# Six transformer layers joined without barriers, and another order inside an attention round

**Profile.** The page is one execution under the profiler, slowest core; times in us unless marked ns, Lnnn a source line. Parts: engine busy times, 40 slices in busy tenths (PEclk is TensorE's granted clock), DMA queues, the critical chain, the costliest instruction groups (busy, mean ns, idle before and its releaser), DMA issues.

```text
span 4898.4 us, 169315 instructions
## 1 busy us (share of the span) xinstructions
PE 4382.4 (89%) x68987; PEld 3042.4 (62%) x68987; DVE 3355.5 (69%) x6986; ACT 3403.0 (69%) x9956; POOL 2242.2 (46%) x1185
## 2 busy tenths in 40 slices
PE   6999987759999799998899988999889998899986
PEld 4888864436666566665566665666656666566664
DVE  5777776567777477774677756777557775577765
ACT  4666642338888388884688856888658886488872
POOL 0000000026666266662566635666346664366652
PEclk9999988879999899999999998999989999999998
DMA  1000000012222022221222211222112222022221
GB/s 55 1 2 2 1 19 0 0 30 65 69 70 68 29 62 70 64 71 36 59 69 65 72 45 50 67 68 71 54 34 70 71 65 70 23 71 66 69 66 49
DMA packets 167610, 243.73 MB, mean 50 GB/s; under 512 B 41180, under 2 KB 65440, under 8 KB 165664
## 3 DMA queue, kind: packets, MB, share of 16 engines
q1 hardware_dynamic: 166816, 232.71, 17.9%
HBM read 27.06 MB, written 4.19 MB: 6 GB/s over the span
## 4 chain that ended last, share of the span: by engine, by line
PE 42%; ACT 24%; issue 12%; DVE 3%; POOL 2%; ACTq 0%; DVEq 0%; DMA 0%; POOLq 0%; SPq 0%
PE ps L1016 13%; ACT arena L1262 11%; PE ps L1116 8%; PE ps L1082 8%; ACT arena L1246 4%; ACT arena L1225 3%; ACT arena L1287 3%; PE ps L1205 3%; PE ps L1190 3%; PE ps L1191 3%; PE ps L1079 2%; ACT arena L1274 1%; PE ps L1054 1%; PE ps L1126 1%; ACT XT L1281 1%
## 5 line engine op out<-in xcount | busy, mean ns | idle before, releaser
L1262 ACT ACTIVATE arena<-ps,arena 128x64 f32<-128x64 f32 x3072 | 1197.3, 418 | 256.1 <-DVE arena L1394 256.0
L1016 PE MATMUL ps<-Wqkv,XS 128*128 128x512 f32 x2304 | 1222.2, 633 | 70.0 <-ACT XT L1281 36.3
L949 POOL TENSOR_TENSOR arena<-arena 128x1024 f32<-128x1024 f32 x192 | 452.1, 2355 | 882.9 <-DVE arena L1357 882.9
L1262 ACT ACTIVATION_READ_ACCUMULATOR arena<-ps,arena 128x1 f32 x3072 | 673.3, 219 | 0.0
L937 POOL TENSOR_TENSOR arena<-arena,half 128x16 f32<-128x16 f32 x192 | 563.0, 2932 | 126.4 <-ACT arena L1262 112.4
L929 POOL TENSOR_TENSOR arena<-arena,half 128x16 f32<-128x16 f32 x192 | 556.7, 2899 | 75.5 <-DVE arena L1368 75.5
L1016 PEld LDWEIGHTS ps<-Wqkv,XS 128*128 128x128 f32 x2304 | 375.5, 195 | 289.2 <-issue 219.9
L1116 PEld LDWEIGHTS ps<-arena 64*64 64x64 f32 x24576 | 392.4, 136 | 212.4 <-issue 211.9
L1365 DVE TENSOR_REDUCE floored<-arena 128x16 f32<-128x1024 f32 x384 | 466.7, 1215 | 78.1 <-ACT arena L1225 77.8
L1116 PE MATMUL ps<-arena 64*64 64x32 f32 x24576 | 422.2, 221 | 73.7 <-issue 68.4
L1082 PEld LDWEIGHTS ps<-arena 64*32 64x32 f32 x24576 | 364.8, 107 | 181.2 <-issue 180.1
(11 more groups left out here) (182 smaller groups left out, 7943.0 us busy)
## 6 DMA issues: line engine op xcount, KB each, us to landing
arena<-arena SPq DMA_DIRECT2D x1152, 128.0 KB
arena<-arena SPq DMA_DIRECT2D x768, 64.0 KB, 2.1
Wqkv<-in_L_ffn_Wqkv SPq DMA_DIRECT2D x7, 1536.0 KB, 6.6
Wo<-in_L_ffn_Wo SPq DMA_DIRECT2D x7, 512.0 KB, 7.4
X<-in_L_attn_x SPq DMA_DIRECT2D x4, 512.0 KB, 6.1
out_x<-X SPq DMA_DIRECT2D x8, 256.0 KB, 2.3
out_x<-arena SPq DMA_DIRECT2D x8, 256.0 KB, 2.2
W<-in_L_ffn_W SPq DMA_DIRECT2D x6, 341.0 KB
```

The costliest lines, as they stand in the source:

```text
L949: nc.gpsimd.tensor_tensor(out=D_qk[:, 0, :], in0=D_t1[:, 0, :], in1=D_t2[:, 0, :], op=ALU.add).then_inc(d_q, 1)
L1016: return nc.tensor.matmul(ps[:, 2 * j + c, :], XS[:, n * P:n * P + P], Wqkv[:, at], start=True, stop=True)
L1262: ins = nc.scalar.activation(D_p[:, 64 * at:64 * at + 64], ps[:, 6 + e, 64 * c:64 * c + 64], ACT.Exp, bias=D_bias[:, at:at + 1], scale=D_r ...
```

**Timings so far.**

| what | before |
|---|---|
| median of 3 runs | 4904.38 us |
| the profiled execution: its time, its span | 4900.16 us, 4898.4 us |
| TensorE busy | 4382.4 us (89%) |
| VectorE, ScalarE, GpSimd busy | 3355.5, 3403.0, 2242.2 us |
| mean granted clock of TensorE | 0.956 of full speed |
| chain that ended last | PE 42%, ACT 24%, issue 12%, DVE 3%, POOL 2% |

**Computes.**

```python
# x: (4, 1024, 128); 16 heads of 64; windows of 32 tokens, each sees itself and the one before
x0 = x
for layer in range(6):
    x = shift_tokens(x)              # width 64..127 moved on by one token
    q, k, v = heads(x_shifted @ Wqkv)
    q, k = rotary(l2norm(q) * qs), rotary(l2norm(k) * ks)
    sim = mask(8.0 * q @ keys_of_two_windows.T)      # 32 x 64 per window and head
    x = x + (softmax(sim) @ values_of_two_windows) @ Wo
    y = shift_tokens(x)
    a, gate = split(layernorm(y) @ W1 + b1)          # 341 each
    x = x + (a * gelu(gate)) @ W2 + b2
```

**Change tried.** The twelve layer barriers are gone, and so are the turn of each tile into XT and the turn back: the residual is added into X in place, and DMAs copy groups of four tiles from X to XM (the same memory as XT, now by tokens) with the upper 64 columns one token on. Weights are loaded as soon as their last reader is done. The first feed-forward group starts inside the last attention round, and the first keys, queries and values of the next layer are made among the last groups. In a round both halves of the scores are adjacent on TensorE, P times V is cut in two around the second half of the query projection, and the second half of P is turned last; on VectorE the second bias follows the second maximum. The first and last rounds are written out. Attention's other functions keep their operations. The lines marked "..." are left out.

```diff
-        def layer_barrier(eng, l, half_of):
-            barrier(eng, 5 * (BEFORE + half_of) + 10 * l)
-            apart(eng)
...
+            def move(l, g):
+                sp.wait_ge(d_x1, T * l + GT * (g + 1))
+                apart(sp)
+                if g >= 2:
+                    sp.wait_ge(d_moved[g % 2], 24 * NG * l + 48 * (g // 2))
+                    apart(sp)
+                tiles = slice(GT * g, GT * g + GT)
+                last = GT - g % 2
+                load(XM[:, tiles, 0:64], X[:, tiles, 0:64], d_moved[g % 2])
+                load(XM[1:P, tiles, 64:P], X[0:P - 1, tiles, 64:P], d_moved[g % 2])
+                load(XM[0:1, GT * g + 1:GT * g + 1 + last, 64:P], X[P - 1:P, GT * g:GT * g + last, 64:P], d_moved[g % 2])
...
+                    next_window(l, k)
+                    if k + 1 < T:
+                        windows(l, k + 1)
+                    if k and k % GT == 0:
+                        move(l, k // GT - 1)
+                for k in range(T):
+                    step(k)
                 sp.wait_ge(d_vnext1, 16 * T * l + 16 * T)
+                sp.wait_ge(d_rope, 2 * l + 2)
                 load_attention(bass.ds((l + 1) % DEPTH, 1))
+                move(l, NG - 1)
+                sp.wait_ge(d_y, T * l + T)
+                apart(sp)
+                load_output(bass.ds((l + 1) % DEPTH, 1))
+                windows(l, T)
+                sp.wait_ge(e_y, NG * l + NG)
+                apart(sp)
+                load_hidden(bass.ds((l + 1) % DEPTH, 1))
...
+            def next_layer(l):
+                add_keys(l, T)
+                norm_keys(l, T)
+                add_queries(l, T)
+                norm_queries(l, T)
+                norm_keys(l, T + 1)
...
-                def turn_x(n):
-                    if not inside(n):
-                        return
-                    pe.wait_ge(d_x1, T * l + n + 1)
-                    apart(pe)
-                    nc.tensor.transpose(ps[:, 5, 0:P], D_x1[:, n % 2, :], ident[:, :]).then_inc(d_xT_ps, 1)
...
+                if c == 0 and n == T:
+                    pe.wait_ge(s_wload, 48 * l + 96)
+                    wait_from_one(pe, e_h, 3 * NG * l + 3 * NG - 4)
+                    wait_from_one(pe, e_xs, NG * l + 2)
...
+                    pe.wait_ge(d_pT, 2 * m - 1 + e)
+                else:
+                    pe.wait_ge(e_xs if e else e_x2, NG * l + 1)
...
-                    scores(k, 0)
-                    project_queries(k + 1, 0)
-                    scores(k, 1)
-                    project_queries(k + 1, 1)
-                    values(k - 1)
-                    turn_keys(k + 1)
-                    turn_p(k, 0)
-                    project_out(k - 1)
-                    project_keys(k + 2, 0)
-                    turn_x(k - 1)
-                    project_keys(k + 2, 1)
-                    project_values(k + 1, 0)
-                    turn_queries(k + 1)
-                    turn_p(k, 1)
-                    project_values(k + 1, 1)
...
+            with pe.Fori(0, DEPTH) as l:
+                def step(k):
+                    scores(l, k, 0)
+                    scores(l, k, 1)
+                    project_queries(l, k + 1, 0)
+                    if k:
+                        values(l, k - 1, (0,))
+                    project_queries(l, k + 1, 1)
+                    if k:
+                        values(l, k - 1, (1,))
+                    turn_keys(l, k + 1)
+                    turn_p(l, k, 0)
+                    if k:
+                        project_out(l, k - 1)
+                    if k + 2 < T:
+                        project_keys(l, k + 2, 0)
+                        project_keys(l, k + 2, 1)
+                    project_values(l, k + 1, 0)
+                    turn_queries(l, k + 1)
+                    project_values(l, k + 1, 1)
+                    turn_p(l, k, 1)
+                for k in range(T - 1):
+                    step(k)
+                scores(l, T - 1, 0)
+                scores(l, T - 1, 1)
+                values(l, T - 2)
+                group_back(l, 0)
+                turn_p(l, T - 1, 0)
+                project_out(l, T - 2)
+                hidden(l, 0, 0)
+                turn_p(l, T - 1, 1)
+                hidden(l, 0, 1)
+                values(l, T - 1)
+                hidden(l, 0, 2)
+                project_out(l, T - 1)
+                group_back(l, 1)
+                for g in range(NG - 2):
+                    hidden(l, g + 1, 0)
+                    if g:
+                        group_x(l, g - 1)
+                    hidden(l, g + 1, 1)
+                    group_back(l, g + 2)
+                    hidden(l, g + 1, 2)
+                    group_y(l, g)
+                project_keys(l, T, 0)
+                project_keys(l, T, 1)
+                hidden(l, NG - 1, 0)
+                group_x(l, NG - 3)
+                hidden(l, NG - 1, 1)
+                hidden(l, NG - 1, 2)
+                group_y(l, NG - 2)
+                project_queries(l, T, 0)
+                project_queries(l, T, 1)
+                group_x(l, NG - 2)
+                group_y(l, NG - 1)
+                project_values(l, T, 0)
+                project_values(l, T, 1)
+                group_x(l, NG - 1)
+                turn_keys(l, T)
+                project_keys(l, T + 1, 0)
+                project_keys(l, T + 1, 1)
+                turn_queries(l, T)
...
-                def group_turn(x):
-                    for j in range(GT):
-                        ins = nc.tensor.transpose(ps[:, 4, j * P:(j + 1) * P], x[:, j * P:(j + 1) * P], ident[:, :])
-                    ins.then_inc(e_xt_ps, 1)
...
-                def keep_x(n):
-                    if not inside(n):
-                        return
-                    act.wait_ge(d_xT_ps, T * l + n + 1)
-                    nc.scalar.copy(XT[0:64, n * P:n * P + P], ps[0:64, 5, 0:P])
-                    nc.scalar.copy(XT[64:128, n * P + 1:n * P + P + 1], ps[64:128, 5, 0:P]).then_inc(d_xT, 1)
...
-                    probabilities(k, 0)
-                    squares(0, k + 1, d_q_ps, d_sq_q)
-                    keep_out(k - 1)
-                    keep_keys(k + 1)
-                    probabilities(k, 1)
-                    squares(1, k + 2, d_k_ps, d_sq_k)
-                    keep_p(k, 0)
-                    keep_x(k - 1)
-                    keep_queries(k + 1)
-                    keep_p(k, 1)
-                    keep_values(k + 1)
...
+                    probabilities(l, k, 0)
+                    squares(l, 0, k + 1, d_q_ps, d_sq_q)
+                    if k:
+                        keep_out(l, k - 1)
+                    keep_keys(l, k + 1)
+                    probabilities(l, k, 1)
+                    if k + 2 < T:
+                        squares(l, 1, k + 2, d_k_ps, d_sq_k)
+                    keep_p(l, k, 0)
+                    keep_queries(l, k + 1)
+                    keep_p(l, k, 1)
+                    keep_values(l, k + 1)
...
-                    row_max(k, 0)
-                    bias(k, 0)
-                    row_max(k, 1)
-                    scale_keys(k + 1)
-                    inverse(k, 0)
-                    bias(k, 1)
-                    normalise(k, 0)
-                    rotate(0, k + 1, d_rot_q)
-                    residual(k - 1)
-                    squared_norm(0, k + 1, d_sq_q, d_ssq_q)
-                    inverse(k, 1)
-                    normalise(k, 1)
-                    squared_norm(1, k + 2, d_sq_k, d_ssq_k)
-                    rotate(1, k + 2, d_rot_k)
...
+            def residual(l, n):
+                dve.wait_ge(d_y, T * l + n + 1)
+                x = X[:, n:n + 1, :]
+                nc.vector.tensor_tensor(x, x, ps[:, None, 4, 0:P], ALU.add).then_inc(d_x1, 1)
...
+                    row_max(l, k, 0)
+                    bias(l, k, 0)
+                    row_max(l, k, 1)
+                    bias(l, k, 1)
+                    scale_keys(l, k + 1)
+                    inverse(l, k, 0)
...
+                statistics(l, 0)
+                row_max(l, T - 1, 0)
+                bias(l, T - 1, 0)
+                row_max(l, T - 1, 1)
+                bias(l, T - 1, 1)
+                centre(l, 0)
+                inverse(l, T - 1, 0)
+                normalise(l, T - 1, 0)
+                residual(l, T - 2)
+                statistics(l, 1)
+                inverse(l, T - 1, 1)
+                normalise(l, T - 1, 1)
+                centre(l, 1)
+                gated(l, 0, 0)
+                gated(l, 0, 1)
+                gated(l, 0, 2)
+                residual(l, T - 1)
+                statistics(l, 2)
+                for g in range(NG - 2):
+                    if g:
+                        group_out(l, g - 1)
+                    gated(l, g + 1, 0)
+                    centre(l, g + 2)
+                    gated(l, g + 1, 1)
+                    gated(l, g + 1, 2)
+                    if g + 3 < NG:
+                        statistics(l, g + 3)
```

(187 more changed lines are left out.)

776 lines of the change are left out of this document (290 added, 486 removed).

**Predicted.** TensorE was taken to set the pace in attention rounds. Rounds 14, groups 3.5 and joints 28 make 45.5 us a layer, 273 in six; with about 10 for the end, 4904 - 283 gives about 4620 us, range 4520 to 4710.

**Outcome.** Run time went down by 5.8%.

| | before | after |
|---|---|---|
| median, range | 4909.1 us, 4901.12 to 4923.74 | 4628.32 us, 4624.68 to 4631.98 |
| ratio to before, 95% interval | | 0.9425 [0.9399, 0.945] |
| span of the profiled execution | 4898.4 us | 4630.2 us |
| mean granted clock | 0.956 | 0.969 |

The account below looks back on a forecast made before the run.

Parts of the forecast that it names:

- What limits: In the attention rounds TensorE sets the pace, busy 95% at a granted clock of 1.00, ScalarE 86% and VectorE 74%.
- The joints' size: Between layers: 30 us of waits and 8 of slow matmuls, about 10 stay, so 28 us a layer; groups 3.5 more.
- the simpler end: After the last layer: the end gets simpler, which saves about 10 us once.
- The rounds: Attention rounds: the removed wait on XT and one transpose, 0.35 + 0.1 us, times 32, give 14 us a layer.
- The order, counted as nothing: Within a round: adjacent scores, split P times V and last turn of P change no TensorE work; counted 0 us.
- The way to lose: Next scores wait for ScalarE's copy of the last P: 1.7 us a round, 192 rounds, 4950 us; chance of slower 0.03.

**Why the prediction was right in its sum, and where its steps missed.**

**The main cause.** 150 of the 268 us saved in the profiled spans come from the five joints between layers (from the last scores of a layer to the first of the next), 134.4 us before and 104.5 us after, and most of that from useful work laid under waits that were there anyway. Another 117 us come from the attention rounds. With no barrier put back, moving the first feed-forward group behind the last attention tile cost 76 us (4628.3 to 4704.6), and moving the next layer's first projections behind the last group cost 40 us (4668.8). Per joint these are 13.5 and 7.5 us of the 29.9. The eight feed-forward groups between them, without the transposes back, save 3.5, and about 5 us are left for the barriers and what wasn't tried. This adds the parts up as if they didn't touch each other, which no run with both moves tests. Part of each is clock: in two windows at the ends of a joint the granted clock was 0.77 and 0.71 of full speed before and 0.93 and 0.84 after, and over whole joints 0.87 and 0.97. The Trainium skill (TensorE: Matmul & The Clock Gate, Part 1) says that the clock follows how busy TensorE has been; these windows agree.

**What limits.** It was said that TensorE sets the pace in the attention rounds. Right: it went from 95% to 99% busy there, and the time followed.

**The joints' size.** Predicted were 28 us a layer, from 30 us of waits and 8 of slow matmuls of which 10 stay, and 3.5 us for the four transposes that each of eight groups loses. Measured: 29.9 us for both, and two groups start 8.71 us apart instead of 9.14. TensorE idled 26.4 us a joint before and 10.1 after, so 10 did stay, and about 16 us were gained as waits. Its busy time fell by another 13.5 us, 3.5 by the transposes and about 10 for the same work at a higher clock. The waits were taken a little too large and the clock a little too small. But the term was multiplied by six. The kernel has five joints: after the last layer the changed kernel still prepares the keys, queries and values of a layer that doesn't follow, and then fetches the saved x. From the start of the last block of matmuls with W2 to VectorE's first step of the final layer norm it takes 24.8 us (4566.59 to 4591.36), before 6.6 (4852.10 to 4858.69). So the stretch from the last scores to the end is 4.6 us longer though its attention side got shorter. The predicted 10 us "for the simpler end" were wrong in sign. The stretch up to the first scores was 6.0 us shorter, but that lies in the part that the change doesn't touch: with barriers and turns kept and only the order changed it was 5.3 us shorter too.

**The rounds.** Predicted was 14 us a layer: a removed wait on XT of 0.35 us and one transpose of 0.1 us, in 32 rounds. The wait averaged 0.21 us in the kernel before. With the old order put back into the joined kernel, 31 rounds took 10.3 us less than before. So the term was about a third too large, in the order for which it was worked out. With the new order in both kernels the same removal is worth 27.6 us a layer (505.7 to 478.1).

**The order, counted as nothing.** This step failed. The order inside a round changes no work of TensorE, but in the joined kernel it is worth 62 us (4689.9 us with the old order, 4628.3 with the new). Its gain isn't in the shortest rounds, 15.1 us with either, but in how often a round is longer: with the old order a gap stood in P times V (probabilities times values) in 55 of 162 rounds in the middle of the layers, with the new one in 11. The split of P times V has no part in it (4625.5 us without the split). The adjacent scores have some 15 us (4640.1 us with them apart; the intervals allow nothing to 31), and the rest goes to the late turn of P or the moves of the bias and the residual, which no run took apart. In the gaps TensorE waits for its own instructions. P times V is 128 matmuls of about 16 ns, each with a weight load, so 256 instructions in 2.07 us. The 16 KB packets of the instruction queue bring about 250 each (551 packets for 68,987 matmuls and as many weight loads), and in the six layers no two start less than 3 us apart. All 79 gaps of P times V in the kernel before end 1.2 to 1.6 us after such a packet has landed, and all 17 in the changed kernel; a moment taken at random does so in 7 of 100 cases. The Trainium skill (Runtime: NRT & Kernel Launch, Instruction fetch mechanics) says that instructions come in blocks of 256, through a first-in first-out store, and that the cost at a block's edge is mostly hidden. The trace agrees on the blocks, and for most of the 551 packets on the hidden cost, but 79 gaps with 68.4 us stand in P times V of the kernel before. Why the new order meets fewer of them stays open.

**The way to lose.** It was feared that the next scores would wait for the copy of the last P, at 4950 us. They didn't: in 162 rounds in the middle of the layers of the changed kernel no wait of TensorE is for it. In one of them the second half of the scores, which needs the copy, starts at 2424.42, and ScalarE ends the copy at 2423.64:

```profile
2423.06 0.58 ACT L1260 COPY arena<-ps 128x512 f32<-128x512 f32 x1 [0.19 <-PE ps L1068]
```

Another version of the fear was true of the kernel before: with the new order alone, barriers and turn of x kept, it took 4944.5 us (1.0086 of before, [1.0055, 1.0116]). The last half of the values then waited for the turned x in every round, 0.48 us on average against 0.21 before, while the gaps in P times V fell from 62 to 11 of 162 rounds. The order and the removed turn must come together.

In the sum, rounds gave 117 us against 84 predicted, joints and groups 150 against 189, and the two ends 1.4 against 10: the misses partly cancel. So it is in part luck that 4620 us came within 9 us of the measured 4628.3. Without the order, which was counted as nothing, the joined kernel took 4689.9 us, 70 above the forecast and near the upper end of its range, 4710.

**What to carry to other kernels.**

Removing a barrier brings what can be put under the chain behind it. Look for the waits at the joint, list the work of the next and the last stage that doesn't depend on them, and give it their place; count as many joints as there really are, and look at what the last turn of the loop prepares in vain. An order that changes no engine's work may still be worth over a per cent, and the same order can lose where one more dependency is left in: judge it in the kernel where it will stand. When a round's shortest time is unchanged and its mean isn't, count how often rounds are long before explaining how long they are. A gap for which the profile names no releaser can be held against the packets of the instruction queue.

**What the runs showed of the hardware that was not expected.**

TensorE can outrun its own instructions. It runs 256 of them in 2.07 us in P times V, and the packets that bring about 250 each never start less than 3 us apart. In the kernel before it stood still there 79 times, for 0.87 us on average.

The second bias, 128x8 numbers, takes 0.12 us in the old place and 2 us in the new one. VectorE's and GpSimd's timelines of the changed kernel:

```profile
2426.39 2.35 POOL L943 TENSOR_TENSOR arena<-arena 128x1024 f32<-128x1024 f32 x1
...
2426.02 0.69 DVE L1389 TENSOR_REDUCE arena<-ps 128x8 f32<-128x512 f32 x1
...
2426.75 2.02 DVE L1397 TENSOR_TENSOR arena<-arena 128x8 f32<-128x8 f32 x1
...
2428.77 1.22 DVE L1383 TENSOR_TENSOR arena<-arena 128x1024 f32<-128x1024 f32 x1
```

It starts while GpSimd adds the keys and ends at 2428.77, with GpSimd's addition (2426.39 + 2.35 = 2428.74). In all 175 rounds in which the second bias starts under that addition, it ends 22 to 29 ns after it. Over the span this group is busy for 391.4 us at a mean of 1019 ns; with the old order it was 63.3 us at 165 ns. The maximum before it (L1389), which reads PSUM, takes its usual 0.69 us though the addition starts within it. The Trainium skill (SBUF — State Buffer, "SBUF: two separate sides") says that VectorE, with two inputs in SBUF, and GpSimd lock a shared port against each other for a whole instruction; these rows agree. So VectorE's busy share rose from 69% to 80% with hardly more work. No cost of it is seen here. The scaled keys behind it had to wait for the same addition anyway: their wait was 198.9 us with the old order and is 4.8 us now. ScalarE, which needs the bias for its second exponentials, is busy with the first ones and the squares until 2430.32.

A gap of TensorE of this kind costs more than it shows. With the old order in the joined kernel, the 55 of 162 rounds in the middle of the layers with such a gap take 16.48 us on average and the others 15.18, 1.30 us less, while the gap in the timeline is 0.99 us.
